# Two chained cross-attention layers: weights loaded by kind, row maxima ahead of the low part on VectorE, four PSUM banks for the first maxima, and the second layer's side work placed anew

## The diff under test

- Each turn's weights were loaded as one group for q, k and v, once the last projection of the turn two before was done, and TensorE waited for the whole group. Now each kind is loaded after the last use of that kind, with a semaphore of its own.
- In a step whose last side entry makes a high and a low part, VectorE reduces the step's last R ahead of that low part; before, after it. TensorE's order is the same.
- In the prologue the R entries alternate between two pairs of banks of the "scores" tile, the first loads, context transposes and projections come in another order, and GpSimd's bias additions wait until the second half of x is normalized.
- In the second layer and at its edge, "den" stands behind its step's other entries, "qT" ahead of "norm_a", projections and context transposes in other steps (transposes one tile per step), and the scores of turn 8 are no longer issued at the end of their preceding step.

```diff
     return {(6, 0): [E("T", t6, 1), E("q", t7, 1), E("v", t7, 0), E("v", t7, 1) + E("T", t7, 0)],
             (7, 0): [[], E("kr", t8, 0), E("kr", t8, 1), []],
             (6, 1): [E("T", t7, 1), [], [], E("kT", t8, 0, 1) + E("norm_a", (b, 1), 0) + E("kr", t9, 0)],
-            (7, 1): [E("norm_b", (b, 1), 0) + E("v", t8, 0) + transposed(1, b, 0, 0, 1, 2, 3), E("qr", t8, 0) + E("v", t8, 1),
-                     E("kr", t9, 1), E("qT", t8, 0)]}[p, n]
+            (7, 1): [E("norm_b", (b, 1), 0) + E("v", t8, 0) + transposed(1, b, 0, 0, 1, 2, 3) + E("qr", t8, 0),
+                     E("v", t8, 1) + E("kr", t9, 1), E("qT", t8, 0), []]}[p, n]
 
 
 def layer1_beside(b, p, n):
 
     t8, t9, t10, t11, t12, t13 = (b * (TURNS0 + TURNS1) + i for i in range(8, 14))
-    s = {(0, 0): [[], E("qr", t9, 0), E("v", t9, 0), E("v", t9, 1), E("kT", t9, 0), E("kT", t9, 1),
-                  E("norm_a", (b, 1), 1) + E("qT", t9, 0), E("norm_b", (b, 1), 1)],
+    s = {(0, 0): [E("qr", t9, 0), E("v", t9, 0), [], E("v", t9, 1), E("kT", t9, 0), E("kT", t9, 1),
+                  E("qT", t9, 0) + E("norm_a", (b, 1), 1), E("norm_b", (b, 1), 1)],
          (1, 0): [transposed(1, b, 1, 0, 1), transposed(1, b, 1, 2, 3), E("qr", t8, 1), E("kr", t10, 0), [], E("qT", t8, 1),
                   E("qr", t9, 1), []],
-         (0, 1): [[], E("kr", t10, 1), [], E("qT", t9, 1) + E("qr", t10, 0), [], [], E("qr", t10, 1), []],
-         (1, 1): [[], E("v", t10, 0), E("v", t10, 1), E("kT", t10, 0, 1), E("kr", t11, 0), E("qT", t10, 0), [], []],
-         (2, 0): [E("qT", t10, 1), E("kr", t11, 1), E("v", t11, 0), E("v", t11, 1), E("qr", t11, 0), E("kT", t11, 0),
+         (0, 1): [E("kr", t10, 1), [], [], E("qT", t9, 1) + E("qr", t10, 0), [], [], E("qr", t10, 1), []],
+         (1, 1): [E("v", t10, 0), [], E("v", t10, 1), E("kT", t10, 0, 1), E("kr", t11, 0), E("qT", t10, 0), [], []],
+         (2, 0): [E("qT", t10, 1) + E("kr", t11, 1), E("v", t11, 0), [], E("v", t11, 1), E("qr", t11, 0), E("kT", t11, 0),
                   E("kT", t11, 1), []],
          (2, 1): [E("qr", t11, 1), [], [], E("qT", t11, 0), [], E("qT", t11, 1), [], []],
          (3, 0): [[] for _ in range(8)],
          (3, 1): [[] for _ in range(8)]}[p, n]
     more = ()
     if b < B - 1:
-        more = {(1, 0): ((1, E("load_x", b + 1) + E("load_c", b + 1, *range(C_RING))),),
+        more = {(1, 0): ((1, E("load_x", b + 1, 0, 1) + E("load_c", b + 1, *range(C_RING))),),
                 (0, 1): ((4, E("norm_a", (b + 1, 0), 0)), (5, E("norm_b", (b + 1, 0), 0))),
                 (1, 1): ((6, E("norm_a", (b + 1, 0), 1)), (7, E("norm_b", (b + 1, 0), 1))),
-                (2, 1): ((1, context(b + 1, 0, 1)), (2, context(b + 1, 2, 3)), (3, context(b + 1, 4, 5)), (4, context(b + 1, 6)),
-                         (5, context(b + 1, 7)), (6, transposed(0, b + 1, 0, 0, 1)), (7, transposed(0, b + 1, 0, 2, 3))),
+                (2, 0): ((4, context(b + 1, 0)), (5, context(b + 1, 1)), (6, context(b + 1, 2)), (7, context(b + 1, 3))),
+                (2, 1): ((1, context(b + 1, 4)), (2, context(b + 1, 5)), (3, context(b + 1, 6)), (4, context(b + 1, 7)),
+                         (6, transposed(0, b + 1, 0, 0, 1)), (7, transposed(0, b + 1, 0, 2, 3))),
                 (3, 0): ((0, E("k", t12, 0)), (1, E("k", t12, 1)), (2, E("q", t12, 0)), (3, transposed(0, b + 1, 1, 0, 1)),
                          (4, transposed(0, b + 1, 1, 2, 3)), (6, E("q", t12, 1))),
-                (3, 1): ((1, E("v", t12, 0)), (2, E("v", t12, 1)), (4, E("T", t12, 0)), (7, E("k", t13, 0) + E("q", t13, 0))),
+                (3, 1): ((0, E("v", t12, 0)), (2, E("v", t12, 1)), (4, E("T", t12, 0)), (7, E("k", t13, 0) + E("q", t13, 0))),
                 }.get((p, n), ())
     for at, entries in more:
         s[at] += entries
@@ -161,7 +162,7 @@
     b, l, p = TURN[t]
     outs = [Entry("out", t, n * HT + i) for i in range(HT)]
     if len(half) == 8:
-        beside[0][:0] = E("den", t, n)
+        beside[0] += E("den", t, n)
         half[2].early += E("recip", t, n)
         half[4].early += E("norm_o", t, n)
         each = 2 if (l, p) == (0, TURNS0 - 1) else 1
@@ -187,10 +188,13 @@
 def make_plan():
     first = Step()
     r = rowmaxes(0, 0) + rowmaxes(0, 1)
-    first.fill = (context(0, *range(TT)) + E("norm_a", (0, 0), 0) + E("norm_b", (0, 0), 0) + E("k", 0, 0)
-                  + transposed(0, 0, 0, 0, 1, 2, 3) + E("q", 0, 0) + E("k", 0, 1) + E("norm_a", (0, 0), 1))
-    between = [E("norm_b", (0, 0), 1), E("v", 0, 0), E("v", 0, 1), transposed(0, 0, 1, 0, 1), transposed(0, 0, 1, 2, 3), E("q", 0, 1),
-               E("k", 1, 0), [], E("T", 0, 0), E("k", 1, 1), E("q", 1, 0), [], [], [], [], E("add_bias", 0, 0, 1)]
+    for i, e in enumerate(r):
+        e.banks = (BANKS + i % 2 * 2, BANKS + i % 2 * 2 + 1)
+    first.fill = (context(0, 0, 1, 2, 3) + E("norm_a", (0, 0), 0) + E("norm_b", (0, 0), 0) + E("k", 0, 0)
+                  + transposed(0, 0, 0, 0, 1, 2, 3) + E("q", 0, 0) + E("norm_a", (0, 0), 1) + context(0, 4, 5, 6, 7)
+                  + E("k", 0, 1) + E("norm_b", (0, 0), 1))
+    between = [[], [], [], transposed(0, 0, 1, 0, 1), transposed(0, 0, 1, 2, 3), E("q", 0, 1), E("v", 0, 0), E("v", 0, 1),
+               E("T", 0, 0), E("k", 1, 0), E("add_bias", 0, 0), E("k", 1, 1), E("q", 1, 0), [], [], E("add_bias", 0, 1)]
     for n, entries in enumerate(between):
         first.fill += r[n:n + 1] + entries
     first.late = True
@@ -202,7 +206,7 @@
         maxima = maxima_beside(t, n)
         per = KT // n_steps
         half = [Step(t, n, tuple(range(i * per, i * per + per))) for i in range(n_steps)]
-        half[-1].late = (l, p, n) in ((0, 6, 0), (0, 7, 1))
+        half[-1].late = (l, p, n) == (0, 6, 0)
         if j > 0:
             add_results(half, *HALVES[j - 1], beside)
         if j > 1 and TURN[HALVES[j - 1][0]][1] == 0:
...
+    for kinds, load in ((("q", "qr"), "load_q"), (("k", "kr"), "load_k"), (("v",), "load_v"), (("out",), "load_o")):
         for t in range(N_TURNS - 2):
-            st = [st for st in steps if any(uses(e, t) for e in st.fill)][-1]
-            at = [n for n, e in enumerate(st.fill) if uses(e, t)][-1]
+            st = [st for st in steps if any(e.kind in kinds and e.t == t for e in st.fill)][-1]
+            at = [n for n, e in enumerate(st.fill) if e.kind in kinds and e.t == t][-1]
             st.fill.insert(at + 1, Entry(load, t + 2))
...
+def on_vector(st):
+
+    at = max([n for n, e in enumerate(st.fill) if e.kind in WORK], default=0)
+    if st.rest and st.fill and st.fill[at].kind in HIGHS:
+        return st.first + st.early, st.fill[:at] + st.rest + st.fill[at:]
+    return st.first + st.early, st.fill + st.rest
+
+
...
             if e.kind == "R":
-                e.banks = (0, 1)
+                e.banks = e.banks or (0, 1)
             else:
                 free = range(BANKS)
                 if st.rest:
                     free = (2,) if e in lasts else (0, 1)
-                elif st.t is None and last[0] and last[0].kind == "R":
-                    free = (2,)
                 e.banks = (min(free, key=lambda b: (last[b].full if last[b] else 0, b)),)
...
             for b in e.banks:
                 last[b] = e
+        for part in on_vector(st):
+            for e in part:
+                if e.kind in WORK and e.kind not in ACT_FREES:
+                    n["dve"] += 1
+                    e.dve = n["dve"]
     return items
...
-        w_in = [sem(f"w_in{i}") for i in range(2)]
-        wo_in = [sem(f"wo_in{i}") for i in range(2)]
+        w_in = {(n, i): sem(f"w{n}_in{i}") for n in ("q", "k", "v", "o") for i in range(2)}
...
+        def maxima_banks(e):
+
+            return work[:, 0:2, :] if e.banks[0] < BANKS else scores[:, e.banks[0] - BANKS:e.banks[1] - BANKS + 1, :]
...
+                ahead, beside = order(st)
+                for e in ahead:
...
-            def load_weights(t):
+            def load_weights(t, n):
                 b, l, p = TURN[t]
+                kinds = {"q": ("q", "qr"), "k": ("k", "kr"), "v": ("v",), "o": ("out",)}[n]
                 if t >= 2:
-                    sp.wait_ge(work_full, max(e.full for e in ITEM.values()
-                                              if e.t == t - 2 and e.kind in ("q", "k", "v", "kr", "qr")))
-
-            def load_out(t):
-                b, l, p = TURN[t]
-                if t >= 2:
+                    sp.wait_ge(work_full, max(e.full for e in ITEM.values() if e.t == t - 2 and e.kind in kinds))
+                if n == "o":
+                    src, dst = WEIGHTS[l]["o"][p * P:(p + 1) * P, :], wo[t % 2][:, :]
+
+            def load_x(b, half):
+                if b > 0:
+                    sp.wait_ge(work_full, ITEM["xt", (b - 1, 1), (XC - 1, half)].full)
+                sp.dma_start(stage[:, tiles_of(half), :], x_rows[b, :, tiles_of(half), :]).then_inc(x_in[half], 16)
...
             sp.dma_start(ident[:, :], ident_t).then_inc(ident_in, 16)
-            for i in range(C_RING):
```

(82 more changed lines are left out.)

## What the kernel has to compute

```python
# layer 0: x (4,1024,512), ctx (4,1024,384)
h = layernorm(x) * gamma + beta
Q, K, V = heads(h @ Wq), heads(ctx @ Wk), heads(ctx @ Wv)    # 16 heads of 64
attn = softmax(Q K^T, axis=-1) * 64 ** -0.5
x = x + (attn V) @ Wo + bo
# layer 1
xn = x * rsqrt(mean(x * x) + 1e-5) * norm_w
q, k, v = heads(xn @ wq), heads(ctx @ wk), heads(ctx @ wv)   # 16 heads of 32
q, k = l2norm(rotate(q)), l2norm(rotate(k))
x = x + (softmax(q k^T * sqrt(32)) v) @ wout
```

## Where the time went without the edit

| | before |
|---|---|
| time, median of 3 runs | 3528.63 us (3525.57 to 3534.49) |
| time of the profiled execution, and its span | 3533.39 us, 3531.6 us |
| TensorE busy | 3224.5 us, 91% |
| VectorE busy | 2379.0 us, 67% |
| ScalarE busy | 1405.2 us, 40% |
| GpSimd busy | 488.7 us, 14% |
| mean granted TensorE clock, share of full | 0.972 |
| first scores matmul starts | 111.40 us |
| first layer, 300 to 500 us: TensorE, VectorE busy | 194.28 us, 133.73 us |
| second layer, 700 to 885 us: TensorE, VectorE busy, granted clock | 160.01 us, 138.30 us, 0.95 |
| 680 to 720 us: TensorE, VectorE busy, granted clock | 25.60 us, 20.55 us, 0.87 |
| chain that ended last, share of the span | PE 73%, DVE 14%, issue 5%, ACT 4%, DMA 3% |

### Its profile

The page is one execution under the profiler, slowest core; times in us unless marked ns, Lnnn a source line. Parts: engine busy times, 40 slices in busy tenths (PEclk is TensorE's granted clock), DMA queues, the critical chain, the costliest instruction groups (busy, mean ns, idle before and its releaser), DMA issues.

```text
span 3531.6 us, 51117 instructions
## 1 busy us (share of the span) xinstructions
PE 3224.5 (91%) x20448; PEld 1631.8 (46%) x20448; DVE 2379.0 (67%) x2805; ACT 1405.2 (40%) x1728; POOL 488.7 (14%) x221
## 2 busy tenths in 40 slices
PE   5899998888999999979999999988899999989897
PEld 3445445444345444534435445454444545545441
DVE  3566667577666666658676666666777666666777
ACT  1333333445533333345543333334564333334554
POOL 1000002243010000224200000032420000003430
PEclk7999999999999999989999999999999999999999
DMA  3001000111120100010111100001011100100001
GB/s 100 11 21 25 23 21 18 41 34 34 30 56 25 24 18 20 21 49 25 32 42 44 31 17 21 25 13 56 18 35 42 55 17 21 28 20 13 26 14 35
DMA packets 178321, 105.88 MB, mean 30 GB/s; under 512 B 81452, under 2 KB 147116, under 8 KB 178088
## 3 DMA queue, kind: packets, MB, share of 16 engines
q1 hardware_dynamic: 178088, 102.60, 10.9%
HBM read 93.12 MB, written 9.42 MB: 29 GB/s over the span
## 4 chain that ended last, share of the span: by engine, by line
PE 73%; DVE 14%; issue 5%; ACT 4%; DMA 3%; SPq 1%; DVEq 0%; POOL 0%; ACTq 0%; POOLq 0%
PE o_acc L652 17%; PE work L678 13%; PE scores L640 12%; PE work L674 11%; PE work L698 9%; PE work L610 4%; DVE tile_max L776 4%; DVE acc L795 4%; PE work L692 3%; ACT probs L725 1%; DVE q_low L870 1%; DVE k_low L870 1%; ACT k_high L740 1%; DMA rows_dram<-recip_t 1%; ACT q_high L740 1%
## 5 line engine op out<-in xcount | busy, mean ns | idle before, releaser
L725 ACT ACTIVATE probs<-scores 128x1024 f32<-128x1024 f32 x1024 | 996.3, 1023 | 517.6 <-PE scores L640 484.9
L795 DVE TENSOR_TENSOR acc<-acc,probs 128x1024 f32<-128x1024 f32 x768 | 960.0, 1272 | 21.6 <-ACT probs L725 1.6
L776 DVE TENSOR_REDUCE tile_max<-work 128x2 f32<-128x1024 f32 x512 | 625.4, 1222 | 386.3 <-PE work L610 386.3
L652 PE MATMUL o_acc<-probs,v_tok 128*64 128x512 f32 (+1 forms) x4096 | 781.7, 616 | 0.1
L912 POOL TENSOR_TENSOR inv<-sumsq,power 128x16 f32<-128x16 f32 x64 | 231.9, 3624 | 2287.2 <-DVE sumsq L861 2287.2
L698 PE MATMUL work<-wo,o_sum 128*128 128x512 f32 x768 | 431.2, 649 | 32.4 <-issue 21.8
L640 PE MATMUL scores<-q_high,k_high 32*128 32x512 f16 (+1 forms) x2048 | 314.4, 400 | 71.3 <-DVE q_low L870 34.4
L610 PE MATMUL work<-k_high,q_high 64*128 64x512 f32 x1024 | 249.5, 480 | 102.4 <-DVE tile_max L776 82.7
L880 DVE TENSOR_TENSOR resid<-work,resid 128x512 f32<-128x512 f32 x384 | 261.5, 684 | 94.0 <-PE work L698 93.2
L652 PEld LDWEIGHTS o_acc<-probs,v_tok 128*64 128x64 f32 (+1 forms) x4096 | 165.6, 123 | 340.2 <-issue 296.1
L640 PE MATMUL scores<-q_high,k_low 32*128 32x512 f16 (+1 forms) x2048 | 309.5, 392 | 0.0
(11 more groups left out here) (74 smaller groups left out, 2779.8 us busy)
## 6 DMA issues: line engine op xcount, KB each, us to landing
recip<-rows_dram SPq DMA_DIRECT2D x380, 64.0 KB, 2.1
wq<-in_L_xattn_Wq_dram SPq DMA_DIRECT2D x32, 256.0 KB, 3.0
stage<-in_x_dram SPq DMA_DIRECT2D x8, 1024.0 KB, 7.3
resid<-in_x_dram SPq DMA_DIRECT2D x8, 1024.0 KB, 5.5
wo<-in_L_xattn_Wo_dram SPq DMA_DIRECT2D x32, 256.0 KB, 2.7
out_dram<-resid SPq DMA_DIRECT2D x8, 1024.0 KB, 4.3
wk<-in_L_xattn_Wk_dram SPq DMA_DIRECT2D x32, 192.0 KB, 2.6
wv<-in_L_xattn_Wv_dram SPq DMA_DIRECT2D x32, 192.0 KB, 3.1
```

Source lines behind the costliest of these rows:

```text
L652: mm = pe.matmul(o_acc[h * d:(h + 1) * d, :], v_tok[par][:, kt, h * d:(h + 1) * d], probs[:, unit_slot(t, n, kt, h // 2), h % 2, :], start ...
L725: act.activation(probs[:, no % RING, :, :], scores[:, unit_banks(t, n, kt, u), :], ACT.Exp, scale=(1.0, float(D1) ** 0.5 / QK_SCALE ** 2)[ ...
L776: dve.tensor_reduce(tile_max[:, qt, :, n:n + 1], work[:, 0:G0, :], AX.X, ALU.max, negate=True).then_inc(dve_freed, 1)
L795: dve.tensor_tensor(a[:, heads, :], before, probs[:, unit_slot(t, n, kt, u), :, :], ALU.add).then_inc(add_ok, 1)
```

## Timing with the edit

| | before | after |
|---|---|---|
| time, median of four runs | 3529.39 us (3525.57 to 3534.49) | 3377.14 us (3376.02 to 3378.76) |
| span of the profiled execution | 3531.6 us | 3376.9 us |
| mean granted TensorE clock | 0.972 | 0.988 |

The account below looks back on a forecast made before the run. The prediction took TensorE, busy 91% of the span, to bound the kernel. Second layer 45, first layer 12, prologue 18 and clock 5 us summed to 80 us, so 3449 us, range 3400 to 3495 us.

Parts of the forecast that it names:

- the three places: Where TensorE's time comes back: second layer 45 us, first layer 12 us, prologue 18 us.
- The sum: Whole kernel: 45 + 12 + 18 + 5 = 80 us less, so 3449 us.
- The first layer's term: First layer: of 9.1 us row-maximum waits per batch element a third, 3 us, comes back; 12 us for four.
- The later release of bank 2: First layer: reducing ahead of a low part frees banks 0 and 1 earlier but bank 2 later; only a third counted.
- only idle time can come back: TensorE: no arithmetic is removed, so the change can only take out idle time, about 300 us in all.
- The second layer: Waits of some 23 us per batch element, 90 us for four, can go; only 45 us counted.
- the halving: Second layer: 45 of 90 us counted, as VectorE is busy 138.30 of 185 us and later denominators delay reciprocals and output products.
- The clock: Clock of 0.87 from 680 to 720 us rises a little with fewer gaps, worth perhaps 5 us in all.
- The prologue: Prologue: faster normalization, four more banks and the new order give about 18 us of 111.40.
- the 8 us I gave it: Prologue: one normalization takes 10.31 us beside GpSimd's bias addition, 1.92 us without it, so 8 us come back.
- The four banks: Prologue: four more banks and the new order raise the normalization's 8 us to about 18 us.
- The feared other side: VectorE waits for reciprocals, delaying work about 3 us in 32 second-layer halves; low parts late; about 3550 us; slower: chance 0.03.

## Review

### Why the prediction was right in kind and wrong in size

The direction and the three places were right: TensorE lost time in the prologue, the first layer and the second, and each gave some back. The sum was 80 us, and 152.3 us came back. The first layer's term was by far the most mis-sized: 12 us were forecast and the stage became 67.4 us shorter.

**The main cause, mis-sized: the order on VectorE.** For the first layer I took TensorE's listed waits for row maxima, 9.1 us per batch element, and counted a third, 12 us in all. With this one reordering alone the kernel before took 3471.7 us instead of 3533.27 us, 61.6 us less; with it alone undone the changed kernel gave back 61.0 us. It is the largest single part of the gain. The plan runs in steps: scores of some key tiles, products with values, then side work. In 109 of them the last side work is a q or k projection, which makes a high and a low part. Before, the path went from the projection through ScalarE's high part (0.61 us), VectorE's low part (0.69 us) and the reduction (1.14 us on the path) before PSUM banks 0 and 1 were free, longer than TensorE's own scores meanwhile (1.87 us). Now the low part runs after the reduction, and the path stays on TensorE: 0.56 us less per step in the first layer (57.9 us over 103 steps). The later release of bank 2, which I held against it, cost nothing that can be seen.

**The step of the reasoning that failed: only idle time can come back, and the idle column shows all of it.** The sum began from this, as no arithmetic is removed. But with as many matmuls as before TensorE's busy time fell by 67.4 us, beside 87.3 us of idle time. In the first layer one gap is listed as 0.34 us but costs 0.59 us from start to start. The rest is hidden in "busy": matmuls that follow each other closely overlap, so the bar ahead of a gap covers its first 0.17 us, and the bar behind it is 0.50 us instead of 0.40 us. With the order alone changed, the first layer's 57.9 us were 30.3 us of idle and 27.6 us of busy time, at the same granted clock of 0.99 before and after. The Trainium skill, Perfetto Trace Analysis, section "Tensor Engine Instruction (MATMUL, LD_WEIGHTS)", says that a matmul's end in a profile is estimated from the instruction and not observed. The bars here agree with that: one of 0.40 us is followed by the next matmul's start after 0.23 us.

The trace of before alone had the better number. Its chain, in a step whose last side work is a v projection and has no low part:

```profile
264.50 2.68 PE work L678 x24
...
269.70 1.87 PE o_acc L652 x8
```

From the end of this projection to the products with values (o_acc) it is 2.52 us, filled by row-maximum matmuls and scores. In a step with a q projection it was 3.10 us (291.47 to 294.57 us), 0.58 us more, and 109 times that is 63 us (an estimate). The share of the low parts in the chain of before, 1% each for q_low and k_low, gives about 70 us (an estimate, from rounded shares) and bounds the gain from above only, since TensorE's own work takes their place on the path.

**The second layer: the sum near, its parts not.** I read 23 us of waits to be had per batch element, 90 us in all, and counted half of it, 45 us, beside some 5 us for the clock. The second layer lost 61.7 us: 35.5 us of idle time and 26.3 us of busy time (1073.4 to 1047.2 us for the same matmuls). The wait for the group of weights came back whole: listed with 24.8 us over the four batch elements, and weights by kind alone took 33.3 us off, 29.8 us of it in the second layer, 21.7 us of that idle. The new places mostly moved the waits. They gave 38.1 us when judged by undoing them, 29.3 us of it in the second layer, but only 12.0 us of these are idle time: in the first batch element 15.0 us of waits went (for the denominators, q_low and the context ring), and idle time fell by 2.4 us. So for these the halving was not too careful.

**The clock: the direction right, 5 us probably several times too few.** The granted clock rose from 0.96 to 0.99 over the first batch element's second layer and from 0.78 to 0.87 over the prologue. In these two places TensorE's busy time fell without one matmul less, by 26.3 us over the four second layers and by 10.2 us (60.3 to 50.1 us) in the prologue. In that second layer clock times busy time is 276 us before and 277 us after, which fits the clock as the reason. A long wait shows how: behind the 8.2 us wait for the weight, at whose end the granted clock was 0.50, the lower of its two levels (1.2 GHz), a k projection took 4.52 us, and 2.94 us where that wait had been removed and the clock was 1.00 (2.4 GHz). No run changed the clock by itself, so what it is worth in the whole time stays open.

**The prologue: 26.5 us instead of 18 us.** The normalization beside GpSimd's bias addition was read rightly: with the addition no longer held back the first scores start 6.4 us later, near the 8 us I gave it, though the whole time shows no difference beyond its spread. The four banks were undervalued: with two, the first scores start 14.7 us later, and the kernel loses 11.1 us. If the parts add up, the remaining 26.5 - 14.7 - 6.4 = 5.4 us belong to the new sequence, which wasn't tried by itself; the start of the first scores also differs by 1 to 2 us between kernels with the same prologue.

**The feared other side did not come.** Denominators sent later were to stall VectorE at their reciprocals and give 3550 us. In the first batch element's second layer these waits on VectorE did grow, from 4.2 to 7.5 us, the longest from 2.6 to 4.6 us, and TensorE's waits for probabilities and output products grew by 4.3 and 3.0 us. That took back part of what the places gave, and nowhere near the 3 us in every half that were feared.

### What to carry to other kernels

Where an engine that is only 67% busy serves the full one in strict order, look at which of its instructions frees something the full engine waits for, and put that ahead of those that nobody awaits; here it was worth 61.6 us without one instruction less. Size such a change by start-to-start distances: a step with the suspected link against one without it, times the number of steps, here 0.58 us times 109. The listed idle time showed 0.34 us of 0.59 us. A long listed wait for a DMA that is simply issued too late, 24.8 us in all here, came back whole, while waits that the placement of work shifted about (15.0 us in one batch element) returned 2.4 us of idle time. Look also at the granted clock behind a long wait: the matmuls there can be slower, and removing the wait gives that back too.

### What the runs showed that I had not expected

A short gap on TensorE is partly counted as busy: 0.25 of 0.59 us in the step shown. The order's gain did not depend on the rest: 61.6 us alone and 61.0 us within the whole, each good to some us.

VectorE's normalization beside GpSimd's addition took 8.59 to 10.31 us instead of 1.91 us, about as long as the 9.02 to 9.18 us that the addition takes itself. Before, two of the four VectorE instructions took 4.76 and 4.72 us and the other two 0.53 us each, beside two GpSimd instructions of 4.54 and 4.71 us. The Trainium skill, SBUF — State Buffer, section "SBUF: two separate sides", says that the port pair which VectorE (in its two-port modes) and GpSimd share is locked for a whole instruction, with the loser waiting. The trace agrees: each slow VectorE instruction lasts about as long as one whole GpSimd instruction.
